# Turning p and q: from TensorE transposes to a trip through DRAM and 32 by 32 transposes on VectorE

## What was changed

In all iterations but the last, p and q are no longer transposed by TensorE. ScalarE and VectorE write them in blocks of 32 columns, SyncE stores each (256 KB) in DRAM and loads it back as blocks in four transfers, and VectorE transposes the 32 by 32 blocks and adds. p's trip comes first in the iteration, then q's store, the scale's store, q's blocks, the scale's broadcast and the coefficients' trip; x's and y's loads are issued after these. q is made ahead of the second residual, the exponent comes after the third split of v, and the squares are summed in other places.

```diff
...
 NT = len(PROJECT_ORDER)
 
 NORMALISE_AFTER = {3: (0,), 5: (1,), 6: (2,), 7: (3,)}
-SQUARES_AFTER = ((), (0,), (1, 2), (3,))
+TURNED_P, TURNED_Q, TURNED_S, TURNED_K = range(1, 5)
+SQUARES_AFTER = ((), (0, 1), (2,), (3,))
 GRAM_ORDER = [e for e, a in PROJECT_ORDER[:C]]
 assert (GB + NT + GB) % RING == 0 and GB == RING
 
...
         p_l = sb("p_l", [P, GB, N])
         q_g = sb("q_g", [P, GB, N])
         d_g = sb("d_g", [P, GB, N])
+        p_moved = sb("p_moved", [P, J, GB, Q])
+        q_moved = sb("q_moved", [P, J, GB, Q])
         e_g = sb("e_g", [P, GB, N])
         edges = sb("edges", [P, A, GB, N])
         kt_whole = sb("kt_whole", [P, GB, N])
...
         s_l, m_l = (in_wv[:, (A + i) * GB * N:(A + i + 1) * GB * N].rearrange("p (b n) -> p b n", b=GB) for i in range(2))
         in_wl = wl_raw[:].rearrange("p c d -> p (c d)")
         in_wg = wg_raw[:].rearrange("p c d -> p (c d)")
+
+        def by_block(m):
+
+            return m[:].rearrange("p b n -> p (b n)").rearrange("p (r b i) -> p b r i", r=J, b=GB)
         edges_t = in_wl[:, :A * GB * N].rearrange("p (a b n) -> p a b n", a=A, b=GB)
         coef_by_node = in_wl[:, A * GB * N:2 * A * GB * N]
         coef_rows = coef_by_node.rearrange("p (n a b) -> p a b n", a=A, b=GB)
...
         scale_by_node = in_wg[:, GB * N:2 * GB * N]
         scale_rows = scale_by_node.rearrange("p (n b) -> p b n", b=GB)
 
+        p_dram = nc.dram_tensor("p_dram", (P, GB * N), F32).ap()
+        q_dram = nc.dram_tensor("q_dram", (P, GB * N), F32).ap()
         scale_dram = nc.dram_tensor("scale_dram", (N, GB), F32).ap()
         coef_dram = nc.dram_tensor("coef_dram", (N, A * GB), F32).ap()
 
...
                     sp.wait_ge(normed, GB * g + b + 1)
                     sp.dma_start(to[b], y_nodes[parity][:, b]).then_inc(y_stored[b], 16)
 
-            def scale_to_rows(g):
-
+            def move_blocks(to, rows, loaded):
+
+                for r in range(J):
+                    sp.dma_start(to[r * Q:(r + 1) * Q].rearrange("p c b i -> p c (b i)"),
+                                 rows.rearrange("(c k) (r e) -> r k c e", k=Q, r=J)[r]).then_inc(loaded, 16)
+
+            def move_p(g):
+                sp.wait_ge(pl_copied, g + 1)
+                sp.dma_start(p_dram, p_l[:].rearrange("p b n -> p (b n)")).then_inc(p_stored, 16)
+                sp.wait_ge(p_stored, 16 * (g + 1))
+                move_blocks(p_moved, p_dram, p_moved_in)
+
+            def move_q_and_scale(g):
+                sp.wait_ge(q_made, g + 1)
+                sp.dma_start(q_dram, q_g[:].rearrange("p b n -> p (b n)")).then_inc(q_stored, 16)
                 sp.wait_ge(root_step, NS * (g + 1))
                 sp.dma_start(scale_dram, row_scale[:, 0]).then_inc(scale_stored, 16)
+                sp.wait_ge(q_stored, 16 * (g + 1))
+                move_blocks(q_moved, q_dram, q_moved_in)
                 sp.wait_ge(scale_stored, 16 * (g + 1))
                 sp.dma_start(scale_by_node,
                              scale_dram.rearrange("n b -> (n b)").partition_broadcast(P)).then_inc(scale_loaded, 16)
...
 
             def transfers(g, parity, y_before=None, x_again=None, x_after=None):
 
+                if g is not LAST:
+                    move_p(g)
+                    move_q_and_scale(g)
+                    coef_to_rows(g)
                 if x_after is not None:
                     sp.wait_ge(x_turned, GB * (g + 2))
                     load_blocks(x_after)
...
                     for b in range(GB):
                         sp.wait_ge(y_stored[b], 16 * (g - 1))
                     sp.dma_start(y_nodes[parity], x_again).then_inc(y_loaded[parity], 16)
-                if g is not LAST:
-                    scale_to_rows(g)
-                    coef_to_rows(g)
                 if y_before is not None:
                     store(g - 1, 1 - parity, y_before)
 
...
 
                 def turn_p():
                     pe.wait_ge(pl_copied, g + 1)
-                    if first:
-                        pe.wait_ge(mask_t_made, 1)
-                    else:
-                        pe.wait_ge(d_made, g)
                     turn(p_l, turn_ps)
 
                 def turn_q():
...
                     pe.wait_ge(s_made, g + 1)
                     turn(q_g, turn_ps)
 
-                if not first:
+                if last:
                     turn_p()
                 for b in range(GB):
                     if first:
...
                         value(g, parity, b, range(C // 2, C))
                     else:
                         value(g, parity, b)
-                    if b == 0:
-                        if first:
-                            turn_p()
-                        else:
-                            turn_q()
-                    if b == 1 and first:
+                    if b == 0 and last:
                         turn_q()
                 if last:
                     aggregates(g, by_graph=True)
...
             def copy_pl(g):
                 act.wait_ge(gram_made, GB * (g + 1))
                 act.wait_ge(diag_masked, 2 * (g + 1))
-                nc.scalar.activation(p_l[:], gram_ps[:, :, 0], ACT.Copy).then_inc(pl_copied, 1)
+                if g is LAST:
+                    nc.scalar.activation(p_l[:], gram_ps[:, :, 0], ACT.Copy).then_inc(pl_copied, 1)
+                else:
+                    nc.scalar.activation(by_block(p_l), gram_ps[:, :, 0].rearrange("p b (r i) -> p b r i", r=J), ACT.Copy)\
+                        .then_inc(pl_copied, 1)
 
             def exp_g(g):
                 act.wait_ge(d_made, g + 1)
...
 
             def split_k(g, last=False):
                 if last:
-                    act.wait_ge(turned, 2 * g + 4)
+                    act.wait_ge(turned, TURNED_K)
                 else:
                     act.wait_ge(kt_made, g + 1)
                 hi_of(kt_hi[:], turn_ps[:] if last else kt_whole[:]).then_inc(kt_hi_made, 1)
...
                 for b in range(GB):
                     if b == 1 and last:
                         exp_g(g)
-                    if b == 2 and not last:
-                        exp_g(g)
                     if b == GB - 1 and last:
                         split_k(g, last=True)
                     split_v(g, b)
+                    if b == 2 and not last:
+                        exp_g(g)
                     if not first and not last:
                         for graph in SQUARES_AFTER[b]:
                             sum_squares(g - 1, 1 - parity, graph)
...
 
             def make_q(g):
                 dve.wait_ge(pl_copied, g + 1)
-                nc.vector.tensor_tensor(q_g[:], gram_ps[:, :, 1], over_nodes(diag[:, :, 1]), ALU.subtract)\
-                    .then_inc(q_made, 1)
+                if g is LAST:
+                    nc.vector.tensor_tensor(q_g[:], gram_ps[:, :, 1], over_nodes(diag[:, :, 1]), ALU.subtract)\
+                        .then_inc(q_made, 1)
+                else:
+                    nc.vector.tensor_tensor(by_block(q_g), gram_ps[:, :, 1].rearrange("p b (r i) -> p b r i", r=J),
+                                            over_nodes(diag[:, :, 1]).rearrange("p b (r i) -> p b r i", r=J),
+                                            ALU.subtract).then_inc(q_made, 1)
+
+            def in_blocks(m):
+                return m[:].rearrange("p b (c i) -> p b c i", c=J)
+
+            def turn_p(g):
+                dve.wait_ge(p_moved_in, 16 * J * (g + 1))
+                nc.vector.transpose(in_blocks(s_l), p_moved[:].rearrange("p c b i -> p b c i")).then_inc(p_turned, 1)
 
             def add_s(g):
-                dve.wait_ge(turned, 2 * g + 1)
-                nc.vector.tensor_tensor(s_l[:], turn_ps[:], p_l[:], ALU.add).then_inc(s_made, 1)
+                if g is LAST:
+                    dve.wait_ge(turned, TURNED_P)
+                    nc.vector.tensor_tensor(s_l[:], turn_ps[:], p_l[:], ALU.add).then_inc(s_made, 1)
+                else:
+                    dve.wait_ge(p_turned, g + 1)
+                    nc.vector.tensor_tensor(in_blocks(s_l), in_blocks(s_l), by_block(p_l), ALU.add).then_inc(s_made, 1)
+
+            def turn_q(g):
+                dve.wait_ge(q_moved_in, 16 * J * (g + 1))
+                nc.vector.transpose(in_blocks(d_g), q_moved[:].rearrange("p c b i -> p b c i")).then_inc(q_turned, 1)
 
             def add_d(g):
-                dve.wait_ge(turned, 2 * g + 2)
-                nc.vector.tensor_tensor(d_g[:], turn_ps[:], q_g[:], ALU.add).then_inc(d_made, 1)
+                if g is LAST:
+                    dve.wait_ge(turned, TURNED_Q)
+                    nc.vector.tensor_tensor(d_g[:], turn_ps[:], q_g[:], ALU.add).then_inc(d_made, 1)
+                else:
+                    dve.wait_ge(q_turned, g + 1)
+                    nc.vector.tensor_tensor(in_blocks(d_g), in_blocks(d_g), by_block(q_g), ALU.add).then_inc(d_made, 1)
 
             def edges_g(g):
                 dve.wait_ge(e_made, g + 1)
...
 
             def edges_l_last(g):
 
```

(17 more changed lines are left out.)

## The program it belongs to

```python
x, adj: x is (128, 128, 512) float32, adj is (128, 128)
def ref(h, causal_mask, W_lang, W_grav, W_V, W_O, gate_logit, log_sigma):
    z_l, z_g, v = (einsum('bnd,ed->bne', h, W) for W in (W_lang, W_grav, W_V))
    not_eye = 1.0 - eye(N)
    zn = z_l / maximum(norm(z_l, axis=-1, keepdims=True), EPS)
    A_l = maximum(einsum('bnd,bmd->bnm', zn, zn), 0.0) * not_eye
    sq = sum(z_g * z_g, axis=-1, keepdims=True)
    d2 = maximum(sq + swapaxes(sq, -1, -2) - 2.0 * einsum('bnd,bmd->bnm', z_g, z_g), 0.0)
    sigma = exp(log_sigma)
    A_g = exp(-d2 / (2.0 * sigma * sigma)) * not_eye
    K_l, K_g = (A * causal_mask / maximum((A * causal_mask).sum(-1, keepdims=True), EPS) for A in (A_l, A_g))
    w_l = sigmoid(gate_logit)
    K = w_l * K_l + (1.0 - w_l) * K_g
    return einsum('bne,de->bnd', einsum('bnm,bmd->bnd', K, v), W_O)
out = layernorm(x + ref(x, adj, ...))      # eps 1e-05, over the last axis
```

## The kernel as it stood

| | |
|---|---|
| median of 3 runs | 1138.89 us (1138.09 to 1140.15) |
| profiled execution, its time | 1141.29 us |
| its span | 1139.5 us |
| busy share: PE, DVE, ACT, POOL | 98%, 69%, 49%, 45% |
| granted TensorE clock, mean | 0.993 |
| 256 KB store out_y, issue to landing | 2.0 us |
| 256 KB load of x's blocks, issue to landing | 4.5 us |
| 256 KB broadcast of the scale, issue to landing | 3.5 us |
| 2 KB store of the scale, issue to landing | 2.6 us |
| 4 KB store of the coefficients, issue to landing | 1.4 us |

### Profiler output for the unedited kernel

How to read it: one execution, slowest core, us unless ns; L and a number is a source line. 1 busy time by engine, 2 the same in 40 slices (tenths; PEclk the granted TensorE clock), 3 DMA queues, 4 the chain that set the end, 5 groups by cost and what they waited for, 6 DMA issues and landing times.

```text
span 1139.5 us, 19391 instructions
## 1 busy us (share of the span) xinstructions
PE 1121.5 (98%) x5817; PEld 960.5 (84%) x5817; DVE 787.5 (69%) x1643; ACT 557.2 (49%) x1010; POOL 508.2 (45%) x1016
## 2 busy tenths in 40 slices
PE   8999999999999999999999999999999999999994
PEld 7888888888888888888888888888888888888883
DVE  4567767666767666767666776666776766776767
ACT  4434454554454554454554454454455455445442
POOL 2035455435445444445544545544545543545522
PEclk9999999999999999999999999999999999999997
DMA  9123444334444334444424444423444424444222
GB/s 240 64 60 75 125 125 130 91 111 111 129 120 130 101 101 120 120 120 132 107 94 122 122 115 138 121 87 116 119 116 133 129 86 117 111 127 122 93 101 74
DMA packets 123376, 129.71 MB, mean 114 GB/s; under 512 B 14944, under 2 KB 80608, under 8 KB 123360
## 3 DMA queue, kind: packets, MB, share of 16 engines
q1 hardware_dynamic: 123360, 129.52, 41.1%
HBM read 95.75 MB, written 33.74 MB: 114 GB/s over the span
## 4 chain that ended last, share of the span: by engine, by line
PE 96%; DVE 1%; DMA 1%; issue 1%; POOL 0%; SPq 0%; ACT 0%; DVEq 0%; POOLq 0%
PE ring L324 46%; PE ring L345 10%; PE ring L343 10%; PE ring L344 10%; PE gram_ps L358 5%; PE gram_ps L357 5%; PE gram_ps L356 5%; PE turn_ps L388 2%; DMA wg_raw<-in_L_gnn_W_grav 1%; PE gram_ps L324 1%; PE turn_ps L324 0%; DVE t_lo L672 0%; DVE stats L880 0%; PE ring L435 0%; SPq L239 0%
## 5 line engine op out<-in xcount | busy, mean ns | idle before, releaser
L672 DVE TENSOR_TENSOR t_lo<-ring,t_hi 128x512 fp32r<-128x512 f32 x256 | 173.3, 689 | 182.4 <-ACT t_hi L539 182.4
L1049 POOL TENSOR_TENSOR xt_lo<-xt_whole,xt_hi 128x512 fp32r<-128x512 f32 x128 | 170.1, 1359 | 235.4 <-ACT xt_hi L539 235.4
L324 PE MATMUL ring<-xt_hi,u_hi 128*128 128x512 f32 x640 | 249.0, 389 | 0.0
L324 PE MATMUL ring<-xt_lo,u_hi 128*128 128x512 f32 x640 | 249.0, 389 | 0.0
L324 PE MATMUL ring<-xt_hi,u_lo 128*128 128x512 f32 x640 | 249.0, 389 | 0.0
L539 ACT ACTIVATE t_hi<-ring 128x512 fp32r<-128x512 f32 x256 | 153.2, 599 | 187.9 <-PE ring L324 181.0
L343 PE MATMUL ring<-wvo_hi,xt_hi 128*128 128x512 f32 x512 | 205.8, 402 | 0.0
L345 PE MATMUL ring<-wvo_hi,xt_lo 128*128 128x512 f32 x512 | 200.3, 391 | 0.0
L344 PE MATMUL ring<-wvo_lo,xt_hi 128*128 128x512 f32 x512 | 199.7, 390 | 0.0
L539 ACT ACTIVATE v_hi<-ring 128x512 fp32r<-128x512 f32 x128 | 75.9, 593 | 252.2 <-PE ring L345 252.2
L358 PE MATMUL gram_ps<-t_hi,xt_lo 128*128 128x256 f32 x512 | 144.9, 283 | 0.0
(11 more groups left out here) (147 smaller groups left out, 1817.3 us busy)
## 6 DMA issues: line engine op xcount, KB each, us to landing
x_blocks<-in_x SPq DMA_DIRECT2D x128, 256.0 KB, 4.5
y_nodes<-in_x SPq DMA_DIRECT2D x16, 1024.0 KB, 7.3
wo_raw<-in_x SPq DMA_DIRECT2D x16, 1024.0 KB, 7.4
out_y<-y_nodes SPq DMA_DIRECT2D x64, 256.0 KB, 2.0
out_y<-wo_raw SPq DMA_DIRECT2D x64, 256.0 KB, 2.0
wl_raw<-coef_dram SPq DMA_DIRECT2D x31, 512.0 KB, 3.6
wg_raw<-scale_dram SPq DMA_DIRECT2D x31, 256.0 KB, 3.5
wl_raw<-in_L_gnn_W_lang SPq DMA_DIRECT2D x4, 256.0 KB, 4.0
```

Of the source, the lines that this page charges most:

```text
L324: last = nc.tensor.matmul(out, lhsT, rhs, start=(n == 0), stop=(n == len(pairs) - 1))
L672: return nc.vector.tensor_tensor(out, whole, hi.bitcast(F32), ALU.subtract)
L1049: nc.gpsimd.tensor_tensor(xt_lo[parity][:, :, b], xt_whole[:, :, b], xt_hi[parity][:, :, b].bitcast(F32), ALU.subtract).then_inc(xt_lo_mad ...
```

## Forecast, written ahead of the run

TensorE was taken to bound the kernel: 1138.9 us less 31 x 0.88 = 27.3 us for the transposes gives a floor of 1111.6 us. With a stall of at most 0.1 us an iteration, 1114 us was predicted, range 1110.5 to 1140 us.

## Timing with the edit

Change in run time: -1.5%.

The changed kernel takes 1122.94 us (median of 4 runs, 1122.05 to 1123.63), the kernel before 1138.49 us beside it. The ratio of the runs is 0.985, with a 95% interval of 0.9835 to 0.9863 (that of the two medians is 0.986). It is 15.6 us faster, where 1138.9 - 1114 = 24.9 us were forecast.

A forecast was written before the change was run, and what follows sets the result against it.

The forecast's parts named there:

- Direction and bound: Whole kernel: TensorE bounds it, busy 98% of the span, and never waits in the steady iterations; chance of faster 0.76.
- Price of the transposes: On TensorE's chain: two groups of four transposes, 0.44 us each, leave 31 iterations, 27.3 us, all on the path.
- The stall: TensorE in each iteration, if the added work delays t_lo: a wait of at most 0.1 us.
- The trips themselves: p and q through DRAM: p at 537 us, q's blocks at 541.2, d at 542.5, coefficients from 544.9 us.
- The slack: Chain from the gram to the first t_lo: 1.4 us of slack, of which the change spends 0.9 us.
- x's loads behind the coefficients: x's loads, issued near 549 us, land before x is turned at 559 us.
- The other side: Both trips on one queue, each 1.5 us longer: t_lo 2.5 us late, about 1173 us; chance of slower 0.19.

## Afterwards

### Why the direction was right and the gain too large

**Direction and bound: right.** The forecast was that TensorE bounds the kernel and never waits in the steady iterations, so taking its eight 128 by 128 transposes out of 31 of the 32 iterations shortens each. An iteration (from the start of its grams to that of the next) fell from 33.95 us to a shortest of 32.98 us, and the kernel from 1138.5 to 1122.9 us, a ratio of 0.985. The forecast was 1114 us, 24.9 us less than before; measured were 15.6 us.

**Price of the transposes: a little low.** The chain showed 0.44 us for a group, 0.88 us for the two, 27.3 us in all. The kernel with the transposes taken out and nothing put in took 1110.1 us beside 1140.1 us, 29.9 us less, and 0.97 us less in an iteration. By stages, the stretch from the first aggregation to the first value product fell from 3.10 to 2.75 us, and that from there to the first projection from 11.49 to 10.88 us: the rest of the price lay in the value products around the groups. This term was 2.6 us too small, and so hid a part of the miss that follows.

**The stall: this step failed.** It was said that TensorE would wait 0.1 us in an iteration at most. In the profiled execution it waited 0.39 us in the mean, 11.3 us over the 29 middle iterations (967.8 us against 956.4 us for the kernel without any transposes); of these, 6.4 us lay before the fourth projection, which waits for the last v_lo (the low part of the fourth graph's v), and 3.0 us before the fifth, which waits for the first t_lo (the low part of the first projection). The first iteration lost another 2.3 us. That is the main cause of the missing gain, and it lies in VectorE's order: d, the sum of q and its transpose, is ready 18.9 us after the grams' start instead of 13.8 us, and behind it stand edges_lt (the masking of the scaled s), a split of v, edges_g (the masking of the exponent), the coefficients, then the split that makes the last v_lo, and behind that the first t_lo.

With edges_lt alone moved into the time in which VectorE waits for q's blocks, and both trips through DRAM still in place, the middle iterations took 32.98 us, as without any transposes, and TensorE's waits there were gone (x's blocks too came late in only 3 of them instead of 15). The profiled executions took 1123.6 us with the change and 1113.2 us with this move, where the kernel without transposes took 1109.3 us. In the medians the move is worth less: 1117.1 us, a ratio of 0.981 against 0.985, about half of the way to the 1110.1 us of the kernel without transposes. Of the 7 us left, 3.9 us are there in the profiled execution too, in its first iteration: 35.0 us instead of 31.1, with a wait of 2.7 us for v_lo and a granted clock of 0.50 for a while behind it. The 3.5 to 7.3 us by which the runs without a profile lay above the profiled one stay open, so the cause is shown for the middle iterations of the profiled executions and not for all of the medians' difference.

**The trips themselves: right; what follows them was put too short.** p's store was put at 2.0 us and d at about 19.0 us after the grams' start; measured were 2.0 us and 18.9 us. GpSimd's scaling of the masked edges was put at 19.7 us; it started at 18.9 us and had its edges at 20.7 us (20.4 us before). The coefficients were to start with the degrees at 544.9 us, which is 21.4 us after the grams' start; they started at 21.9 us in the mean and at 23.5 us at the latest, and in every middle iteration it was VectorE's edges_g, not GpSimd, that came last before them. Before, edges_lt and edges_g took 0.69 us each in the middle iterations, and GpSimd's edges came last in all of them. The sum kept VectorE's operations at those durations. Now d and the scale arrive almost together, the masks and GpSimd's scaling run side by side, and the two masks took 1.36 and 1.10 us in the mean: together 1.0 us an iteration more than before, in a chain that had 18.9 + 1.3 + 0.6 + 1.1 = 21.9 us to the degrees, where 20.5 us had been the mean before.

In 15 of the 29 middle iterations edges_lt began while GpSimd's operation ran, and took 2.1 us; their mean was 33.63 us. In the other 14 it began first and took 0.68 us, while edges_g behind it took 1.5 us; their mean was 33.09 us. Yet holding GpSimd back until edges_lt was done did not remove the cost: the time stayed at 1122.3 us, since edges_g then met GpSimd's operation (1.75 us in the mean), and both masks together kept their 77 us over the whole kernel.

The Trainium skill, "SBUF — State Buffer", section "SBUF: two separate sides", says that a VectorE operation with two inputs in SBUF and a GpSimd operation that reads SBUF can't have their shared ports at once, and the loser is blocked for the whole of the other's instruction. The traces agree: both masks read two tensors in SBUF, and edges_lt ended at 538.50 us where GpSimd's operation, begun at 535.97, ended at 537.96 us; edges_lt took 2.08 us, of which 1.54 us lay inside it. Where edges_lt began first it kept its 0.68 us, and GpSimd's operation took up to 2.02 us.

**The slack: read at the wrong place.** The slack of 1.4 us was taken from the first t_lo, for the fifth projection, and in a single iteration. That wait did come, with 3.0 us in all, but the larger one is the one before it, the fourth projection's for the last v_lo: 25.8 - 23.4 = 2.4 us of slack before, of which the faster TensorE took 1.0 us and the later degrees 1.35 us, so that on average nothing was left and the later iterations of the spread waited. That single iteration had its degrees at 21.35 us, the latest of the 29 middle ones (mean 20.5 us), so a start of the coefficients at 21.4 us looked almost unchanged.

**x's loads behind the coefficients: this step missed too.** They were to land before x is turned. x's blocks landed in 6.4 us instead of 4.5, and x was turned late in 15 of the 29 middle iterations, by 0.2 us on average and 1.5 us at most; d came late with it, at 20.3 us after the grams' start where x was 1.5 us late. The 15 iterations with late x took 33.52 us in the mean, the 14 with x in time 33.21 us, so 0.23 of the 0.39 us of waiting was there without it. With x's loads put ahead of the coefficients' trip they came in time, but the scale's broadcast took 4.6 us instead of 3.5, and the kernel took 1125.1 us, no less (ratio 0.9858 against 0.9849). With edges_lt and the last split of v both moved ahead instead, x was late in 20 of the 29, and all 29 together lost only 2.5 us: late blocks cost little where VectorE's order leaves slack. Their share in the changed kernel was not measured by itself. What the new order buys shows when it is undone: with x's and y's loads ahead of the trips the kernel took 1303.9 us, because p's store needed 7.5 us instead of 2.0.

**The other side.** The strongest way named to a slower kernel, each trip 1.5 us longer than summed, didn't come about: q's blocks landed 2.6 us after their issue, 0.6 us more than estimated, and q's store, issued 11.2 us after the grams' start instead of 11.5 us, made up for half of it.

### What to carry to other kernels

When work leaves the engine that bounds a kernel, every chain beside it loses that much slack: list for each wait of the bounding engine the slack as a mean over many iterations, and put the new latency against the smallest of them, not against the one that looks last. An operation keeps its old duration only if its neighbours in time stay the same; two-input VectorE operations that come to lie beside a GpSimd operation should be moved into idle time (here one line was worth 0.39 us an iteration in the profile) rather than GpSimd held back. Latency-critical transfers go ahead of bulk loads on the same queue (here 1122.9 us against 1303.9 us).

### What the runs showed of the hardware

The overlap of a VectorE mask with two SBUF inputs and a GpSimd multiplication lengthened them in the changed kernel: edges_lt from 0.69 to 2.08 us, the multiplication from 1.57 us (its mean in the kernel without transposes) to as much as 2.07 us.

A TensorE that had waited 2.6 us came back at half its clock. In the kernel with x's and y's loads first, the granted clock was 1.00 before the wait that ended at 581.26 us, and 0.50 (1.2 GHz) from 582 to 586 us; matmuls of 128 by 512 then started 0.43 us apart instead of 0.23 us, and were back at 0.23 us only from 587.7 us on. The waits for v_lo summed to 117.6 us in that kernel's 29 middle iterations, while these took 29 x (39.44 - 32.98) = 187 us more than their work. The clock can account for most of the other 70 us: its mean over these 1143.6 us was 0.94, and 6% of them are 69 us (an estimate, and at most that, since a low clock costs nothing while TensorE waits). An estimate that counted only the waits fell short.
